# Three buffers for the split x, and another order for the loads and splits of the first groups, in a low-rank conditioned layer

## The chip, the core and the metric

One core of one Trainium2 chip runs the kernel. The metric is the device time of the whole program in microseconds (us), the median of several executions.

## The reference

Of a batch of 128 items, each has 64 rows of 256 features. Every item has a low-rank matrix `s` (256 x 16), used as both factors, and a conditioning vector.

```python
z1 = einsum('bfi,bir->bfr', x, s) / 256
z  = einsum('bfr,bor->bfo', z1, s) / 16
y  = einsum('bfi,oi->bfo', x, W) + fc_bias + z + cond[:, None, :]
out = x + gelu(y)            # erf form
```

## The kernel before

The batch is cut into 16 groups of 8 items (512 columns, the features on 128 partitions in two chunks). One packed array holds each group's x, v and u (the two layouts of `s`): 896 KB. All matmuls are float32r, so each operand is split into a rounded part (`_hi`) and a rest (`_lo`).

For a group g the steps are, by engine:

- ACT rounds x to `x_hi` (L298; in two chunks at L287 for groups 0 to 3) and v (L282) and u (L305). It also rounds the masked rank product (`round_z1`: L311 and L313), and applies gelu in PSUM (L318).
- DVE subtracts to get `x_lo` (L375; one chunk, L369, for the first groups), masks the rank product (`mask_z1`, L390), splits it (`split_z1`, L396 and L399) and adds x to the result (`add_residual`, L380). It also splits the bias (L425 to L433).
- POOL makes the rest of v (L233), of u (L238), and of the second x chunk of groups 2 and 3 (`split_x_last`, L243). In the trace's lines the rest of v is named `v_hl` and the rest of u `u_lo_bias`.
- PE does `ranks(g)` (8 matmuls, L489: x times v), `main(g)` (12 matmuls, L498: x times W) and `finish(g)` (4 matmuls of u_hi, L538, and 4 of u_lo with the bias rows, L543), in that rotation: from group 4 on, ranks(g), main(g), finish(g-1).
- SP issues all DMAs on one queue: loads in pieces (L150) for groups 0 to 3 and whole (L154) from group 4 on, two small DMAs of bias rows for each group (L159), and the stores (L164).

Every engine works its list in written order, and all waits are semaphores. The list of each engine is written out for groups 0 to 3 and is a loop from group 4 on. In that loop DVE does x_lo(g+1), mask(g), add(g-2), split_z1(g). There are two buffers of x_hi, x_lo, v and the rank product, three of the output, u and the z1 tiles. `split_x(g)` waits until ranks and main of group g-2 are done (`z1_done`, `main_done`). `finish(g)` waits for `split_z1(g)`, u's two parts and the bias rows. `ranks(g)` waits for x_lo(g) and the rest of v(g).

On SP the first wait stands behind the u pieces of groups 0 and 1: `bias_lo_ready`, which DVE gives when the bias is split, since the bias rows are DMAs from that tile.

Of the kernel before, what the change touches and what calls it, by code (L numbers as in the profile page):

```python
# [6 lines left out]
F32R = mybir.dt.float32r  # L7
ACT = mybir.ActivationFunctionType
ALU = mybir.AluOpType

P = 128
B, F, D, R = 128, 64, 256, 16
C = D // P
# [5 lines left out]
N = GB * F  # L19
# [7 lines left out]
WARM_UP = 13  # L27
LOOKAHEAD = 5
YBUFS = 3
UBUFS = 3  # L30
ZBUFS = 3


def low_rank_layer(nc, packed, wT, cond_fc_bias, out):
    with ExitStack() as ctx:
        def sb(name, shape, dtype):
            return ctx.enter_context(nc.sbuf_tensor(name, shape, dtype))
# [8 lines left out]
        w_raw = sb("w_raw", [P, C, D], F32)  # L46
        w_hi = sb("w_hi", [P, C, D], F32R)
        w_lo = sb("w_lo", [P, C, D], F32R)
        x_hi = [sb(f"x_hi{s}", [P, C, N], F32R) for s in range(2)]
        x_lo = [sb(f"x_lo{s}", [P, C, N], F32R) for s in range(2)]  # L50
        v_hl = [sb(f"v_hl{s}", [P, C * NQ, 2, QR], F32R) for s in range(2)]
        u_hi = [sb(f"u_hi{s}", [P, NQ, D], F32R) for s in range(UBUFS)]
        u_lo_bias = [sb(f"u_lo_bias{s}", [P, NQ, D], F32R) for s in range(UBUFS)]
# [61 lines left out]
        def x_of(g):  # L115
            return raw[:, g * IN_LEN:g * IN_LEN + X_LEN]
# [7 lines left out]
        def f32(ap):  # L124
            return ap.bitcast(F32)

        def flat(ap):
            return ap.rearrange("p c n -> p (c n)")
# [17 lines left out]
        @block.sync  # L146
        def _(sp):
            def load_piece(g, piece):
                at, n = PIECES[piece]
                sp.dma_start(raw[:, g * IN_LEN + at:g * IN_LEN + at + n],  # L150
                             packed[g, :, at:at + n]).then_inc(early[g][piece], 16)

            def load(g):
                sp.dma_start(raw[:, g * IN_LEN:(g + 1) * IN_LEN], packed[g]).then_inc(landed[g], 16)  # L154

            def load_bias_rows(g):
                for half in range(2):
                    at = QR + half * QB
                    sp.dma_start(f32(flat(u_lo_bias[g % UBUFS][at:at + QB, :, :])),  # L159
                                 f32(bias_hl[QB * g:QB * (g + 1), half, :])).then_inc(bias_rows[g % UBUFS], 16)  # L160

            def store(g):
                sp.wait_ge(added, g + 1)
                sp.dma_start(out[g], x_of(g)).then_inc(stored, 16)  # L164

            for c in range(C):
                load_piece(0, f"x{c}")
                sp.dma_start(w_raw[:, c, :], wT[:, c, :]).then_inc(w_landed[c], 16)  # L168
            load_piece(0, "v")
            sp.dma_start(cond_fc[:, :], cond_fc_bias).then_inc(cond_landed, 16)  # L170
            for g in (1, 2):
                for piece in ("x0", "x1", "v"):
                    load_piece(g, piece)
            for g in range(2):
                load_piece(g, "u")
            sp.wait_ge(bias_lo_ready, 1)
            load_bias_rows(0)
            for piece in ("x0", "x1", "v"):
                load_piece(3, piece)
            load_bias_rows(1)  # L180
            for g in (2, 3):
                load_piece(g, "u")
            load_bias_rows(2)
            for g in range(EARLY, LOOKAHEAD):
                load(g)

            for g in range(G - 2):
                if EARLY <= g + LOOKAHEAD < G:
                    load(g + LOOKAHEAD)
                if g + UBUFS < G:  # L190
                    sp.wait_ge(y_done, g + 1)
                    load_bias_rows(g + UBUFS)
                store(g)

            for o in range(C):
                cols = slice(o * N, (o + 1) * N)
                sp.wait_ge(chunk_added, o + 1)
                sp.dma_start(out[G - 2, :, cols], x_of(G - 2)[:, cols]).then_inc(part_stored, 16)
            for n, (q, o) in enumerate(LAST_PARTS):
                cols = last_cols(q, o)  # L200
                sp.wait_ge(part_added, n + 1)
                sp.dma_start(out[LAST, :, cols], x_of(LAST)[:, cols]).then_inc(part_stored, 16)
            sp.wait_ge(stored, 16 * (G - 2))
            sp.wait_ge(part_stored, 16 * (C + len(LAST_PARTS)))

        @block.gpsimd
        def _(pool):
# [28 lines left out]
            def split_u(g):  # L236
                pool.wait_ge(u_hi_ready, g + 1)
                nc.gpsimd.tensor_tensor(flat(u_lo_bias[g % UBUFS][0:QR, :, :]), u_of(g)[0:QR, :],  # L238
                                        flat(f32(u_hi[g % UBUFS][0:QR, :, :])), ALU.subtract).then_inc(u_lo_ready, 1)

            def split_x_last(g):
                pool.wait_ge(x_hi_ready, x_hi_count(g, 1))
                nc.gpsimd.tensor_tensor(x_lo[g % 2][:, 1, :], x_of(g)[:, N:2 * N],  # L243
                                        f32(x_hi[g % 2][:, 1, :]), ALU.subtract).then_inc(x_lo_last_ready, 1)

            for c in range(C):
                pool.wait_ge(w_hi_ready, c + 1)
# [4 lines left out]
            split_x_last(2)  # L252
            split_v(2)
            split_u(0)
            split_x_last(3)
            split_v(3)
            split_u(1)
            split_v(4)
            split_u(2)
            split_u(3)  # L260
            for g in range(4, LAST):
                split_v(g + 1)
# [4 lines left out]
        def _(act):  # L267
# [16 lines left out]

            def split_x_chunk(g, c):
                act.wait_ge(early[g][f"x{c}"], 16)
                nc.scalar.copy(x_hi[g % 2][:, c, :], x_of(g)[:, c * N:(c + 1) * N]).then_inc(x_hi_ready, 1)  # L287

            def split_x(g):
                if g >= 2:  # L290
                    act.wait_ge(z1_done, g - 1)
                    act.wait_ge(main_done, g - 1)
                if g < EARLY:
                    for c in range(C):
                        split_x_chunk(g, c)
                else:
                    act.wait_ge(landed[g], 16)
                    nc.scalar.copy(flat(x_hi[g % 2][:, :, :]), x_of(g)).then_inc(x_hi_ready, C)  # L298

            def split_u(g):  # L300
                if g < EARLY:
# [13 lines left out]
            def gelu(g):  # L315
                act.wait_ge(y_done, g + 1)
                y = py[g % YBUFS][:, :, :]
                nc.scalar.activation(y, y, ACT.Gelu).then_inc(gelu_done, 1)  # L318
# [8 lines left out]
            split_v(2)  # L327
            round_z1(0)
            split_u(0)
            split_x(3)  # L330
            split_v(3)
            round_z1(1)
            split_u(1)
            gelu(0)
            round_z1(2)
            split_x(4)
            split_v(4)
            gelu(1)
            split_u(2)
            round_z1(3)  # L340
            split_u(3)
            for g in range(4, LAST - 1):
                split_x(g + 1)
                split_v(g + 1)
# [18 lines left out]
        def _(dve):  # L363
            def split_x_chunk(g, c):
                if g == 0 and c == 0:
                    dve.wait_ge(first_x_hi, 1)
                else:
                    dve.wait_ge(x_hi_ready, x_hi_count(g, c))
                nc.vector.tensor_tensor(x_lo[g % 2][:, c, :], x_of(g)[:, c * N:(c + 1) * N],  # L369
                                        f32(x_hi[g % 2][:, c, :]), ALU.subtract).then_inc(x_lo_ready[c], 1)  # L370

            def split_x(g):

                dve.wait_ge(x_hi_ready, x_hi_count(g, C - 1))
                nc.vector.tensor_tensor(flat(x_lo[g % 2][:, :, :]), x_of(g), flat(f32(x_hi[g % 2][:, :, :])),  # L375
                                        ALU.subtract).then_inc(x_lo_ready[1], 1)

            def add_residual(g):
# [61 lines left out]
            mask_z1(1)  # L440
            split_x_chunk(3, 0)
            split_z1(1)
            add_residual(0)
            mask_z1(2)
            split_x(4)
            split_z1(2)
            add_residual(1)
# [18 lines left out]
        def _(pe):  # L466
# [8 lines left out]
            def ranks(g):  # L475

                for c in range(C):
                    wait_x_lo(g, c)
                pe.wait_ge(v_lo_ready, g + 1)
                if g >= 2:  # L480
                    pe.wait_ge(z1_split, g - 1)
                s = g % 2
                for q in range(NQ):
                    cols = slice(q * QN, (q + 1) * QN)
                    n = 0
                    for c in range(C):
                        for x in (x_hi, x_lo):
                            n += 1
                            last = nc.tensor.matmul(  # L489
                                pz[s][:, cols], v_hl[s][:, c * NQ + q, :, :].rearrange("p a r -> p (a r)"),  # L490
                                x[s][:, c, cols], start=n == 1, stop=n == 2 * C)
                last.then_inc(z1_done, 1)

            PASSES = (w_hi, x_hi), (w_hi, x_lo), (w_lo, x_hi)

            def main_pass(g, o, c, n, y, cols=slice(0, N)):
                w, x = PASSES[n]
                return nc.tensor.matmul(y, w[:, c, o * P:(o + 1) * P], x[g % 2][:, c, cols],  # L498
                                        start=(c, n) == (0, 0), stop=False, skip_group_check=True)

            def main_half(g, o):
# [140 lines left out]
```

## Time and profile before

| | us |
|---|---|
| median of 3 runs (92.76 to 92.91) | 92.83 |
| the profiled execution, whole program | 92.97 |
| its span, first to last instruction | 91.3 |
| PE busy | 80.3 |
| DVE busy | 76.1 |
| ACT busy | 65.7 |
| POOL busy | 40.0 |

Busy time is summed over the whole span. A row of the timeline has an instruction's start, its length, its engine and line, what it writes from what it reads, and in brackets how long the engine stood idle ahead of it and what ended that. A row of the chain of waits has a start, a length and what the end of the program was waiting for at that time.

### The profile page before, as it was taken

The numbers are of one execution on the slowest core, as the hardware profiler recorded it, in microseconds if no ns is written. First come the engines' busy times: TensorE is split into PE (matmuls) and PEld (weight loads), VectorE is DVE, ScalarE is ACT, GpSimd is POOL, SyncE is SP. The second block draws the span as 40 slices with busy tenths as digits, with TensorE's granted clock in tenths as the row PEclk, the third lists the DMA queues.
The fourth block names the chain that finished last, engine by engine and source line by source line (L and its number), as shares of the span: only waits on it lengthen the run. The fifth ranks groups of instructions, "written<-read, shape, count | busy, mean of one in ns | idle before, by whom it ended". The sixth has DMA issues, their size and how long they took to land.

```text
span 91.3 us, 1439 instructions
## 1 busy us (share of the span) xinstructions
PE 80.3 (88%) x473; PEld 68.9 (76%) x473; DVE 76.1 (83%) x96; ACT 65.7 (72%) x106; POOL 40.0 (44%) x47
## 2 busy tenths in 40 slices
PE   5869999989479959999999999999999999799810
PEld 3437678978268758989898989898989896799800
DVE  3675999770896699999999999999999999969920
ACT  6144976928809979797979797979797979739410
POOL 5436496940351480808080808080808086650000
PEclk9999999999999999999999999999999999999995
DMA  1799938889989909898999898989898606050594
GB/s 28 257 253 336 376 93 266 251 352 333 337 368 300 351 28 290 341 292 329 296 356 294 343 311 347 292 325 288 323 324 329 265 27 237 0 230 4 198 364 139
DMA packets 7545, 23.89 MB, mean 262 GB/s; under 512 B 945, under 2 KB 2225, under 8 KB 7537
## 3 DMA queue, kind: packets, MB, share of 16 engines
q1 hardware_dynamic: 7536, 23.79, 74.8%
q8 instruction: 4, 0.07, 0.3%
q14 instruction: 5, 0.03, 0.1%
HBM read 15.14 MB, written 8.39 MB: 258 GB/s over the span
## 4 chain that ended last, share of the span: by engine, by line
DVE 64%; DMA 10%; SPq 9%; ACT 6%; issue 4%; PE 2%; ACTq 0%
DVE x_lo L375 16%; DVE raw L380 16%; DVE pz L390 10%; DVE z_rest L396 9%; DVE z_hl L399 9%; DMA cond_fc<-cond_fc_bias 5%; DMA raw<-packed 5%; SPq L159 4%; SPq L150 4%; ACT x_hi L298 2%; PE py L498 2%; ACT z_hl L311 1%; DVE bias L425 1%; ACT py L318 1%; SPq L168 1%
## 5 line engine op out<-in xcount | busy, mean ns | idle before, releaser
L233 POOL TENSOR_TENSOR v_hl<-raw,v_hl 128x256 fp32r<-128x256 f32 x16 | 13.6, 850 | 32.4 <-DVE x_lo L375 29.3
L498 PE MATMUL py<-x_hi,w_hi 128*128 128x512 f32 (+1 forms) x68 | 25.1, 384 | 1.4 <-ACT w_hi L273 1.1
L498 PE MATMUL py<-x_lo,w_hi 128*128 128x512 f32 (+1 forms) x68 | 25.0, 383 | 0.1
L498 PE MATMUL py<-x_hi,w_lo 128*128 128x512 f32 (+1 forms) x68 | 24.7, 378 | 0.0
L238 POOL TENSOR_TENSOR u_lo_bias<-raw,u_hi 64x512 fp32r<-64x512 f32 x16 | 20.6, 1289 | 4.0 <-ACT u_hi L305 4.0
L311 ACT CAST z_hl<-pz 64x512 fp32r<-64x512 f32 x16 | 9.3, 581 | 13.5 <-DVE pz L390 13.5
L489 PE MATMUL pz<-x_hi,v_hl 128*128 128x256 f32 x64 | 16.2, 286 | 1.8 <-POOL v_hl L233 1.8
L380 DVE TENSOR_TENSOR raw<-py,raw 128x1024 f32<-128x1024 f32 x14 | 17.0, 1217 | 0.9 <-ACT py L318 0.7
L375 DVE TENSOR_TENSOR x_lo<-raw,x_hi 128x1024 fp32r<-128x1024 f32 x12 | 14.9, 1246 | 3.3 <-ACT x_hi L298 3.0
L489 PE MATMUL pz<-x_lo,v_hl 128*128 128x256 f32 x64 | 16.0, 283 | 0.0
L498 PEld LDWEIGHTS py<-x_hi,w_hi 128*128 128x128 f32 x68 | 12.6, 189 | 4.1 <-ACT x_hi L287 1.1
L318 ACT ACTIVATE py<-py 128x1024 f32<-128x1024 f32 x15 | 14.9, 999 | 0.0
L498 PEld LDWEIGHTS py<-x_hi,w_lo 128*128 128x128 f32 x68 | 12.7, 188 | 2.6 <-POOL w_lo L248 0.2
L498 PEld LDWEIGHTS py<-x_lo,w_hi 128*128 128x128 f32 x68 | 12.7, 189 | 2.5 <-DVE x_lo L369 0.8
L489 PEld LDWEIGHTS pz<-x_hi,v_hl 128*128 128x128 f32 x64 | 12.2, 191 | 2.8 <-issue 1.7
L396 DVE TENSOR_TENSOR z_rest<-pz,z_hl 64x512 f32<-64x512 f32 x16 | 10.9, 684 | 2.3 <-ACT z_hl L311 1.9
L298 ACT CAST x_hi<-raw 128x1024 fp32r<-128x1024 f32 x12 | 12.5, 1044 | 0.0
L538 PE MATMUL py<-z_hl,u_hi 128*128 128x256 f32 x64 | 10.7, 284 | 1.9 <-DVE z_hl L399 1.9
L489 PEld LDWEIGHTS pz<-x_lo,v_hl 128*128 128x128 f32 x64 | 12.3, 192 | 0.0
L538 PEld LDWEIGHTS py<-z_hl,u_hi 128*128 128x128 f32 x64 | 9.6, 189 | 3.2 <-DVE z_hl L399 2.3
L399 DVE TENSOR_TENSOR z_hl<-z_rest,pz 64x512 fp32r<-64x512 f32 x16 | 11.1, 692 | 0.6
L390 DVE TENSOR_TENSOR pz<-pz,mask 128x512 f32<-128x512 f32 x16 | 11.1, 697 | 0.4
(37 smaller groups left out, 78.0 us busy)
## 6 DMA issues: line engine op xcount, KB each, us to landing
raw<-packed SPq DMA_DIRECT2D x12, 896.0 KB, 7.0
outT<-raw SPq DMA_DIRECT2D x14, 512.0 KB, 3.9
raw<-packed SPq DMA_DIRECT2D x12, 256.0 KB, 4.1
raw<-packed SPq DMA_DIRECT2D x4, 128.0 KB, 4.5
u_lo_bias<-bias_hl SPq DMA_DIRECT2D x32, 8.0 KB
outT<-raw SPq DMA_DIRECT2D x2, 256.0 KB, 3.0
outT<-raw SPq DMA_DIRECT2D x4, 128.0 KB, 2.6
w_raw<-wT SPq DMA_DIRECT2D x2, 128.0 KB, 3.4
```

What stands on the lines that cost most here:

```text
L233: nc.gpsimd.tensor_tensor(v_hl[g % 2][:, :, 1, :], v_of(g).rearrange("p (a r) -> p a r", r=QR), f32(v_hl[g % 2][:, :, 0, :]), ALU.subtract ...
L238: nc.gpsimd.tensor_tensor(flat(u_lo_bias[g % UBUFS][0:QR, :, :]), u_of(g)[0:QR, :], flat(f32(u_hi[g % UBUFS][0:QR, :, :])), ALU.subtract). ...
L298: nc.scalar.copy(flat(x_hi[g % 2][:, :, :]), x_of(g)).then_inc(x_hi_ready, C)
L318: nc.scalar.activation(y, y, ACT.Gelu).then_inc(gelu_done, 1)
L375: nc.vector.tensor_tensor(flat(x_lo[g % 2][:, :, :]), x_of(g), flat(f32(x_hi[g % 2][:, :, :])), ALU.subtract).then_inc(x_lo_ready[1], 1)
L380: nc.vector.tensor_tensor(x_of(g), flat(py[g % YBUFS][:, :, :]), x_of(g), ALU.add).then_inc(added, 1)
L390: nc.vector.tensor_tensor(pz[g % 2][:, :], pz[g % 2][:, :], mask[:, :, :, :].rearrange("p q b f -> p (q b f)"), ALU.mult).then_inc(z1_mask ...
L396: nc.vector.tensor_tensor(z1_rest[g % 2][QR:P, :], pz[g % 2][0:QR, :], f32(z1_hl[g % ZBUFS][0:QR, :]), ALU.subtract).then_inc(z1_rest_read ...
L399: nc.vector.tensor_tensor(z1_hl[g % ZBUFS][QR:P, :], z1_rest[g % 2][QR:P, :], pz[g % 2][QR:P, :], ALU.add).then_inc(z1_split, 1)
L489: last = nc.tensor.matmul(pz[s][:, cols], v_hl[s][:, c * NQ + q, :, :].rearrange("p a r -> p (a r)"), x[s][:, c, cols], start=n == 1, stop ...
L498: return nc.tensor.matmul(y, w[:, c, o * P:(o + 1) * P], x[g % 2][:, c, cols], start=(c, n) == (0, 0), stop=False, skip_group_check=True)
L538: return nc.tensor.matmul(y, u_hi[g % UBUFS][:, q, o * P:(o + 1) * P], z1_hl[g % ZBUFS][:, q * QN:(q + 1) * QN], start=False, stop=False, ...
```

## The change

Five things change.

- x_hi and x_lo get three buffers, so `split_x(g)` waits for group g-3 where it waited for g-2.
- SP issues the three x and v pieces of group 3 ahead of the wait for the bias, and the bias rows of group 2 behind the whole load of group 4.
- ACT rounds u(1) and u(2) one place earlier each, x and v of group 4 ahead of the rank product of group 2, and u(3) ahead of the rank product of group 3.
- POOL splits u(1) ahead of the second x chunk of group 3, and u(2) ahead of v(4).
- DVE masks the rank product of group 2 ahead of the residual add of group 0.

```diff
+XBUFS = 3
...
-        x_hi = [sb(f"x_hi{s}", [P, C, N], F32R) for s in range(2)]
-        x_lo = [sb(f"x_lo{s}", [P, C, N], F32R) for s in range(2)]
+        x_hi = [sb(f"x_hi{s}", [P, C, N], F32R) for s in range(XBUFS)]
+        x_lo = [sb(f"x_lo{s}", [P, C, N], F32R) for s in range(XBUFS)]
...
             for g in range(2):
                 load_piece(g, "u")
-            sp.wait_ge(bias_lo_ready, 1)
-            load_bias_rows(0)
             for piece in ("x0", "x1", "v"):
                 load_piece(3, piece)
-            load_bias_rows(1)
+            sp.wait_ge(bias_lo_ready, 1)
+            for g in range(2):
+                load_bias_rows(g)
             for g in (2, 3):
                 load_piece(g, "u")
-            load_bias_rows(2)
             for g in range(EARLY, LOOKAHEAD):
                 load(g)
+            load_bias_rows(2)
...
             split_u(0)
+            split_u(1)
             split_x_last(3)
             split_v(3)
-            split_u(1)
+            split_u(2)
             split_v(4)
-            split_u(2)
             split_u(3)
...
             def split_x(g):
-                if g >= 2:
-                    act.wait_ge(z1_done, g - 1)
-                    act.wait_ge(main_done, g - 1)
+                if g >= XBUFS:
+                    act.wait_ge(z1_done, g - XBUFS + 1)
+                    act.wait_ge(main_done, g - XBUFS + 1)
...
             split_u(0)
+            split_u(1)
             split_x(3)
             split_v(3)
             round_z1(1)
-            split_u(1)
+            split_u(2)
             gelu(0)
-            round_z1(2)
             split_x(4)
             split_v(4)
+            round_z1(2)
             gelu(1)
-            split_u(2)
+            split_u(3)
             round_z1(3)
-            split_u(3)
...
             split_z1(1)
+            mask_z1(2)
             add_residual(0)
-            mask_z1(2)
             split_x(4)
             split_z1(2)
```

SP, from the x pieces of group 2 to the first whole loads. `raw<-packed` are loads (128x512: an x chunk or u; 128x256: v; 128x1792: a whole group), `u_lo_bias` with its buffer's number is a pair of bias rows. Before:

```order
L150 DMA raw<-packed 128x512 x2
L159 DMA u_lo_bias0<-bias_hl 4x512 x2
L150 DMA raw<-packed 128x512 x2
L150 DMA raw<-packed 128x256
L159 DMA u_lo_bias1<-bias_hl 4x512 x2
L150 DMA raw<-packed 128x512 x2
L159 DMA u_lo_bias2<-bias_hl 4x512 x2
L154 DMA raw<-packed 128x1792 x2
```

and changed:

```order
L151 DMA raw<-packed 128x512 x4
L151 DMA raw<-packed 128x256
L160 DMA u_lo_bias0<-bias_hl 4x512 x2
L160 DMA u_lo_bias1<-bias_hl 4x512 x2
L151 DMA raw<-packed 128x512 x2
L155 DMA raw<-packed 128x1792
L160 DMA u_lo_bias2<-bias_hl 4x512 x2
L155 DMA raw<-packed 128x1792
```

The load of group 4 has moved ahead of one bias pair, and group 3's three pieces (the last two of the x4 and the row behind it) ahead of the wait that stands at `u_lo_bias0`.

ACT, from the u of group 0 to the u of group 3 (the numbers are those of buffers: the x_hi of group 4 is `x_hi0` before, `x_hi1` after). Before:

```order
L305 CAST u_hi0<-raw 128x512
L287 CAST x_hi1<-raw 128x512 x2
L282 CAST v_hl1<-raw 128x4x64
L311 CAST z1_hl1<-pz1 64x512
L313 CAST z1_sel1<-z1_hl1 64x512
L305 CAST u_hi1<-raw 128x512
L318 ACTIVATE py0<-py0 128x1024
L311 CAST z1_hl2<-pz0 64x512
L313 CAST z1_sel2<-z1_hl2 64x512
L298 CAST x_hi0<-raw 128x1024
L282 CAST v_hl0<-raw 128x4x64
L318 ACTIVATE py1<-py1 128x1024
```

and changed:

```order
L306 CAST u_hi1<-raw 128x512
L288 CAST x_hi0<-raw 128x512 x2
L283 CAST v_hl1<-raw 128x4x64
L312 CAST z1_hl1<-pz1 64x512
L314 CAST z1_sel1<-z1_hl1 64x512
L306 CAST u_hi2<-raw 128x512
L319 ACTIVATE py0<-py0 128x1024
L299 CAST x_hi1<-raw 128x1024
L283 CAST v_hl0<-raw 128x4x64
L312 CAST z1_hl2<-pz0 64x512
L314 CAST z1_sel2<-z1_hl2 64x512
L319 ACTIVATE py1<-py1 128x1024
```

The x and v of group 4 now stand ahead of the two casts of group 2's rank product.

POOL, from the rest of u(0) on. Before:

```order
L238 TENSOR_TENSOR u_lo_bias0<-raw,u_hi0 64x512
L243 TENSOR_TENSOR x_lo1<-raw,x_hi1 128x512
L233 TENSOR_TENSOR v_hl1<-raw,v_hl1 128x4x64
L238 TENSOR_TENSOR u_lo_bias1<-raw,u_hi1 64x512
L233 TENSOR_TENSOR v_hl0<-raw,v_hl0 128x4x64
```

and changed:

```order
L239 TENSOR_TENSOR u_lo_bias0<-raw,u_hi0 64x512
L239 TENSOR_TENSOR u_lo_bias1<-raw,u_hi1 64x512
L244 TENSOR_TENSOR x_lo0<-raw,x_hi0 128x512
L234 TENSOR_TENSOR v_hl1<-raw,v_hl1 128x4x64
L239 TENSOR_TENSOR u_lo_bias2<-raw,u_hi2 64x512
```

The rest of u(1) now runs directly behind that of u(0), and the two splits that ranks(3) waits for come one place later.

## Rows read from the trace of the kernel before

**Rows 1.** The page, its part 1: busy time of each engine.

```profile
PE 80.3 (88%) x473; PEld 68.9 (76%) x473; DVE 76.1 (83%) x96; ACT 65.7 (72%) x106; POOL 40.0 (44%) x47
```

**Rows 2.** Timeline of PE: the four places where it starts after an idle time.

```profile
19.44 0.71 PE L543 MATMUL py<-z_sel,u_lo_bias 72*128 72x256 f32 x4 [0.39 <-issue]
...
25.73 0.74 PE L538 MATMUL py<-z_hl,u_hi 128*128 128x256 f32 x4 [1.87 <-DVE z_hl L399]
...
32.91 0.36 PE L489 MATMUL pz<-x_hi,v_hl 128*128 128x256 f32 x1 [1.11 <-POOL v_hl L233]
...
78.13 0.36 PE L489 MATMUL pz<-x_hi,v_hl 128*128 128x256 f32 x1 [0.71 <-POOL v_hl L233]
```

**Rows 3.** The chain of waits, from the load of group 4 on.

```profile
16.84 4.64 DMA raw<-packed
...
21.93 1.05 ACT x_hi L298
...
23.01 1.23 DVE x_lo L375
...
25.71 1.22 DVE raw L380
...
28.71 0.61 ACT u_hi L305
...
30.31 1.47 DVE x_lo L375
...
35.11 1.23 DVE x_lo L375
...
76.07 1.22 DVE x_lo L375
```

**Rows 4.** Timeline of SP's queue: DMA issues of the first groups.

```profile
3.76 3.90 SPq L150 DMA_DIRECT2D raw<-packed  x8
10.53 1.35 SPq L159 DMA_DIRECT2D u_lo_bias<-bias_hl  x2
11.92 1.38 SPq L150 DMA_DIRECT2D raw<-packed  x3
13.35 1.23 SPq L159 DMA_DIRECT2D u_lo_bias<-bias_hl  x2
14.62 0.92 SPq L150 DMA_DIRECT2D raw<-packed  x2
...
16.84 0.92 SPq L154 DMA_DIRECT2D raw<-packed  x2
```

**Rows 5.** Windows: stretch, length, granted clock, DMA share, GB/s.

```profile
7.70:9.10 1.40, 1.00 1.07 379
...
11.90:12.50 0.60, 1.00 0.03 10
```

**Rows 6.** All instructions of L154, the twelve whole loads: issue to landing.

```profile
DMA to landing us min/median/max: 4.6/7.0/9.4
```

**Rows 7.** Timeline of ACT and DVE: gelu(0), the add of group 0, the mask of group 2.

```profile
17.89 1.00 ACT L318 ACTIVATE py<-py 128x1024 f32<-128x1024 f32 x1
...
18.93 1.23 DVE L380 TENSOR_TENSOR raw<-py,raw 128x1024 f32<-128x1024 f32 x1 [0.67 <-ACT py L318]
...
20.07 0.69 DVE L390 TENSOR_TENSOR pz<-pz,mask 128x512 f32<-128x512 f32 x1
```

**Rows 8.** Timeline of POOL and DVE: splits that run beside each other, and one alone.

```profile
11.51 1.29 POOL L243 TENSOR_TENSOR x_lo<-raw,x_hi 128x512 fp32r<-128x512 f32 x1 [0.41 <-ACT x_hi L287]
...
12.18 1.17 DVE L369 TENSOR_TENSOR x_lo<-raw,x_hi 128x512 fp32r<-128x512 f32 x1
...
14.12 1.29 POOL L238 TENSOR_TENSOR u_lo_bias<-raw,u_hi 64x512 fp32r<-64x512 f32 x1 [0.17 <-ACT u_hi L305]
...
15.55 0.69 DVE L369 TENSOR_TENSOR x_lo<-raw,x_hi 128x512 fp32r<-128x512 f32 x1
...
29.40 1.29 POOL L238 TENSOR_TENSOR u_lo_bias<-raw,u_hi 64x512 fp32r<-64x512 f32 x1 [3.07 <-ACT u_hi L305]
```

More of the change, by code:

```diff
@@ L242, in split_x_last @@
                 pool.wait_ge(x_hi_ready, x_hi_count(g, 1))
-                nc.gpsimd.tensor_tensor(x_lo[g % 2][:, 1, :], x_of(g)[:, N:2 * N],
-                                        f32(x_hi[g % 2][:, 1, :]), ALU.subtract).then_inc(x_lo_last_ready, 1)
+                nc.gpsimd.tensor_tensor(x_lo[g % XBUFS][:, 1, :], x_of(g)[:, N:2 * N],
+                                        f32(x_hi[g % XBUFS][:, 1, :]), ALU.subtract).then_inc(x_lo_last_ready, 1)
             for c in range(C):
@@ L286, in split_x_chunk @@
                 act.wait_ge(early[g][f"x{c}"], 16)
-                nc.scalar.copy(x_hi[g % 2][:, c, :], x_of(g)[:, c * N:(c + 1) * N]).then_inc(x_hi_ready, 1)
+                nc.scalar.copy(x_hi[g % XBUFS][:, c, :], x_of(g)[:, c * N:(c + 1) * N]).then_inc(x_hi_ready, 1)
             def split_x(g):
-                if g >= 2:
-                    act.wait_ge(z1_done, g - 1)
-                    act.wait_ge(main_done, g - 1)
+                if g >= XBUFS:
+                    act.wait_ge(z1_done, g - XBUFS + 1)
+                    act.wait_ge(main_done, g - XBUFS + 1)
                 if g < EARLY:
@@ L297, in split_x @@
                     act.wait_ge(landed[g], 16)
-                    nc.scalar.copy(flat(x_hi[g % 2][:, :, :]), x_of(g)).then_inc(x_hi_ready, C)
+                    nc.scalar.copy(flat(x_hi[g % XBUFS][:, :, :]), x_of(g)).then_inc(x_hi_ready, C)
             def split_u(g):
@@ L368, in split_x_chunk @@
                     dve.wait_ge(x_hi_ready, x_hi_count(g, c))
-                nc.vector.tensor_tensor(x_lo[g % 2][:, c, :], x_of(g)[:, c * N:(c + 1) * N],
-                                        f32(x_hi[g % 2][:, c, :]), ALU.subtract).then_inc(x_lo_ready[c], 1)
+                nc.vector.tensor_tensor(x_lo[g % XBUFS][:, c, :], x_of(g)[:, c * N:(c + 1) * N],
+                                        f32(x_hi[g % XBUFS][:, c, :]), ALU.subtract).then_inc(x_lo_ready[c], 1)
             def split_x(g):
                 dve.wait_ge(x_hi_ready, x_hi_count(g, C - 1))
-                nc.vector.tensor_tensor(flat(x_lo[g % 2][:, :, :]), x_of(g), flat(f32(x_hi[g % 2][:, :, :])),
+                nc.vector.tensor_tensor(flat(x_lo[g % XBUFS][:, :, :]), x_of(g), flat(f32(x_hi[g % XBUFS][:, :, :])),
                                         ALU.subtract).then_inc(x_lo_ready[1], 1)
@@ L490, in ranks @@
                                 pz[s][:, cols], v_hl[s][:, c * NQ + q, :, :].rearrange("p a r -> p (a r)"),
-                                x[s][:, c, cols], start=n == 1, stop=n == 2 * C)
+                                x[g % XBUFS][:, c, cols], start=n == 1, stop=n == 2 * C)
                 last.then_inc(z1_done, 1)
@@ L497, in main_pass @@
                 w, x = PASSES[n]
-                return nc.tensor.matmul(y, w[:, c, o * P:(o + 1) * P], x[g % 2][:, c, cols],
+                return nc.tensor.matmul(y, w[:, c, o * P:(o + 1) * P], x[g % XBUFS][:, c, cols],
                                         start=(c, n) == (0, 0), stop=False, skip_group_check=True)
```

## The prediction

> **What bounds the kernel now.** I read the page's busy times first: PE is busy for 88% of the span and DVE for 83% [rows 1], so neither alone explains the time. The timeline of PE comes next. From group 5's ranks at 32.91 to group 15's at 78.13 PE goes without a stop, and the one idle time that ends that stretch is 0.71 us [rows 2]. DVE is as full there: its x_lo split returns at 35.11 and, nine groups later, at 76.07, so one group costs 40.96 / 9 = 4.55 us [rows 3]. This stretch is a rigid block. The change alters no instruction of it, only the buffer wait ahead of x_hi, which ends no idle time there; so the block can only begin earlier or later as a whole.
>
> What can move is its beginning. Ahead of 32.91 PE stands idle at three places that matter: 0.39 us in finish(1), 1.87 us ahead of finish(2), and 1.11 us ahead of ranks(5) [rows 2]. The last two hang on DVE, and the chain of waits says why: the whole load of group 4 is issued at 16.84 and lands 4.64 us later, at 21.48; ACT rounds it at 21.93, DVE makes x_lo(4) at 23.01, and only behind that, in DVE's written order, come split_z1(2), the add of group 1 at 25.71 and, through ACT, x_lo(5) at 30.31 [rows 3]. The block begins when x_lo(5) ends, at 30.31 + 1.47 = 31.78; PE follows 1.13 us later, at 32.91.
>
> **SP.** Its first 14 issues are done at 3.76 + 3.90 = 7.66, then it waits for the bias until 10.53 [rows 4]. Group 3's three pieces cost 13.35 - 11.92 = 1.43 us of issue [rows 4]; they now lie wholly in that wait (done at about 9.1). A bias pair costs 14.62 - 13.35 = 1.27 us [rows 4], and one pair moves from ahead of the load of group 4 to behind it. So that load is issued at 16.84 - 1.43 - 1.27 = 14.14. The DMA engines can take it: they are full at 379 GB/s from 7.70 to 9.10, but move 10 GB/s from 11.90 to 12.50, while SP's queue is only just filling again [rows 5]. Group 3's 640 KB fill that hole. With the 4.64 us of [rows 3] the load lands at 18.78. The pieces of u(2) and u(3) are now issued directly ahead of it, where a pair of 1.27 us stood between; if all of that came back as delay it would land at 20.05. The far bound is the longest landing of any whole load, 9.4 us [rows 6]: 23.54. I take 18.8, since the row is this very load with the same pieces ahead of it, and 9.4 belongs to loads with others queued ahead.
>
> **ACT.** x_hi(4) now stands ahead of round_z1(2). The u cast behind round_z1(1) is u(2) and not u(1), of the same length, so gelu(0) still ends at about 17.89 + 1.00 = 18.89 [rows 7]. x_hi(4) runs from 18.9 to 19.95 with its 1.05 us [rows 3]. The third x buffer costs and gives nothing here: the cast of group 4 was held back by the load and by ACT's own order, with the buffer long free, and in the block ACT has no wait of that kind on the chain. Its price is zero; nothing covers for it, as no instruction is added.
>
> **POOL and DVE.** This is the place that costs. u_lo(1) now starts directly behind u_lo(0), at 14.12 + 1.29 = 15.41, and runs 1.29 us to 16.70 [rows 8]. DVE wants x_lo of group 3's first chunk at 15.55, where it ran alone in 0.69 us [rows 8]. The same split beside a POOL split took 1.17 us from 12.18, that is to 13.35, 0.55 us after POOL's end at 12.80 [rows 8]. So it will end at 16.70 + 0.55 = 17.25 instead of 16.24. I price it so; the bounds are no delay (0.69 us) and a full wait.
>
> From there by DVE's list: split_z1(1) takes what split_z1(2) takes, 25.71 - 23.01 - 1.23 = 1.47 us [rows 3], to 18.72. Group 2's mask is next and takes 0.69 [rows 7], to 19.41; its input, ranks(2), is done by then. The add of group 0 no longer waits for gelu(0) at all and takes 1.23 [rows 7], to 20.64. x_lo(4) finds its x_hi ready since 19.95. From the start of x_lo(4) to the add of group 1 is 25.71 - 23.01 = 2.70 us [rows 3], so that add starts at 20.66 + 2.70 = 23.36, **2.35 us earlier**.
>
> From the add of group 1 to the end of x_lo(5) two pieces fall away. The u(3) cast of 0.61 us at 28.71 [rows 3], which stood between the z1 casts and x_hi(5), now lies earlier, behind gelu(1). And x_lo(5) took 1.47 us beside a POOL split that had begun at 29.40 [rows 8]; that split goes earlier with its cast, so it takes 1.23 like the next one [rows 3], 0.24 less. So x_lo(5) ends 2.35 + 0.61 + 0.24 = **3.20 us earlier**, at 28.58, and ranks(5) starts at 29.71.
>
> PE must be ready for that. Its finish(1) begins at about 18.75, and its second half no longer waits for u_lo(1), so it is done earlier than before (19.44 + 0.71) [rows 2]. POOL's two splits for ranks(3) come one place later, but POOL had idle time there. The 1.87 us ahead of finish(2) go, and of the 1.11 us some remain, as DVE still sets the beginning of the block.
>
> By the Trainium skill ("SBUF — State Buffer", section Who interferes with whom) a VectorE instruction with two SBUF inputs and a GpSimd instruction that reads SBUF exclude each other, and the later one blocks until the first ends. If the DVE split then still needed its whole 0.69 us it would end at 17.39, and the sum would be 3.06 us. That speaks against moving u_lo(1) there; the row's 0.55 us after POOL's end goes with the rule but for a small part of the length.
>
> **The sum.** The profiled execution took 92.97 us; less 3.2 it is 89.77. It lies 0.14 us above the median of 92.83, so the predicted median is **89.6 us**. Without any delay of the x_lo split it would be about 89.4; with the load landing at 20.05 instead of 18.8, x_hi(4) would end 0.5 us after DVE wants it, and the time is 90.1. Where PE and DVE meet at the end (0.71 us of idle at 78.13 [rows 2]) the same two splits on POOL and DVE meet again, and a shift may turn that either way by up to its own size.
>
> **Rivals.**
>
> *The load of group 4 lands late.* x_hi(4) may start as late as 20.66 - 1.05 = 19.6 without cost. Past that, each microsecond is one of the end. For: u(2), u(3) and the load now follow without a gap, and the queue holds group 3 as well. Against: the hole at 11.90. For a landing at 20.5 to 21.5 the time is 90.5 to 91.5.
>
> *The change doesn't do what it says.* Loads are limited by the DMA engines and not by their issue, and the load lands at 21.48 as before. Then 1.9 us of the 3.2 are lost and the time is 91.5. Against it speaks the hole [rows 5].
>
> *Slower, by ACT's new order.* round_z1(2) now stands behind x_hi(4), so PE's finish(2) hangs on the landing of group 4 by two ways, ACT's and DVE's. The point at which it costs more than the change gives is a landing at 19.6 + 3.2 = 22.8, 8.7 us after issue. The longest landing of a whole load is 9.4 us [rows 6]; with that, 23.54, the time is 89.6 + 3.9 = 93.5. Against: the median is 7.0 and the shortest, this very load, 4.6 [rows 6].
>
> *More than forecast.* The 0.71 us ahead of ranks(15) go as well, because POOL's split of v there starts clear of DVE's: 88.9.
>
> **Chances.** Forecast (89.0 to 90.2) 0.58; late load (90.2 to 91.3) 0.18; as late as before or later, yet faster (91.3 to 92.6) 0.07; better than 89.0 0.06; no change 0.03; slower 0.08. About 0.2% (0.19 us) is what a measurement of this kernel can tell from no change. So faster 0.89, same 0.03, slower 0.08. The range is 88.8 to 91.3: it takes in the first two cases and most of the better one, some 8 in 10; the forecast's own range is 89.0 to 90.2.
>
> **What would show it.** Right: SP issues the load of group 4 near 14.1 and it lands near 18.8; x_hi(4) runs at 18.9; the DVE split of group 3 lengthens to some 1.7 us at 15.55; the add of group 1 starts near 23.4, finish(2) has no wait of its own, and ranks(5) starts near 29.7, with a distance of 45.2 us from there to ranks(15), as before. Wrong: ACT's x_hi(4) waits for a DMA beyond 19.6; PE waits in finish(1) or ranks(3) for POOL; the load of group 6, which is not issued earlier than before as it follows the store of group 0, makes ACT wait inside the block; or the block itself takes longer than before.

## The result and the profile after

The changed kernel takes **91.92 us** (median of 8, 91.53 to 92.33) where the kernel before takes 92.88 (8 executions); the ratio is 0.9889, interval 0.9864 to 0.9914. Ratios and their intervals use only the executions within 1.5% of the fastest of their kernel, while medians are over all of them. The interval lies clear of 1, so the change is faster, but by 0.96 us (1.1%) and not by 3.2: the forecast of 89.6 us was wrong, and the time lies outside the range of 88.8 to 91.3. The profiled execution took 91.88 us, 1.09 less than that of before (92.97).

The page's busy line of the changed kernel answers to [rows 1]:

```profile
PE 81.1 (90%) x473; PEld 69.7 (77%) x473; DVE 78.2 (87%) x96; ACT 65.6 (73%) x106; POOL 40.6 (45%) x47
```

The timeline of PE answers to [rows 2]: the places where it starts after idle time, up to the end of the block.

```profile
20.12 0.75 PE L539 MATMUL py<-z_hl,u_hi 128*128 128x256 f32 x4 [1.48 <-DVE z_hl L400]
25.40 0.74 PE L539 MATMUL py<-z_hl,u_hi 128*128 128x256 f32 x4 [0.28 <-DVE z_hl L400]
31.85 0.36 PE L490 MATMUL pz<-x_hi,v_hl 128*128 128x256 f32 x1 [0.57 <-POOL v_hl L234]
77.05 0.36 PE L490 MATMUL pz<-x_hi,v_hl 128*128 128x256 f32 x1 [0.69 <-POOL v_hl L234]
```

From 31.85 to 77.05 are 45.20 us; before it was 45.22. The block only moved, by 1.06 us. The wait ahead of finish(2) shrank from 1.87 to 0.28, but finish(1) has a new one of 1.48.

The chain of waits, as in [rows 3]:

```profile
14.27 7.23 DMA raw<-packed
21.60 1.06 ACT x_hi L299
22.68 1.23 DVE x_lo L376
25.38 1.23 DVE raw L381
29.46 1.23 DVE x_lo L376
```

The load of group 4 is issued 2.57 us earlier than before and lands at 21.50, where it landed at 21.48. x_lo(4) starts only 0.33 us earlier. Behind that, from the add of group 1 to the end of x_lo(5), the chain takes 5.31 us, and 6.07 before: 0.76 less. 0.33 and 0.76 are the 1.09 us of the result.

SP's queue, as in [rows 4], has the issues where they were forecast:

```profile
10.67 2.60 SPq L160 DMA_DIRECT2D u_lo_bias<-bias_hl  x4
13.31 0.92 SPq L151 DMA_DIRECT2D raw<-packed  x2
14.27 0.43 SPq L155 DMA_DIRECT2D raw<-packed  x1
```

Directly ahead of the load of group 4 stand the two u pieces. In the kernel before, a bias pair stood between them and the load; it is this line of SP's timeline of before:

```profile
15.57 1.23 SPq L159 DMA_DIRECT2D u_lo_bias<-bias_hl  x2
```

The timeline of POOL and DVE, as in [rows 8], shows the second surprise:

```profile
14.27 2.54 POOL L239 TENSOR_TENSOR u_lo_bias<-raw,u_hi 64x512 fp32r<-64x512 f32 x2 [0.17 <-ACT u_hi L306]
15.69 2.93 DVE L370 TENSOR_TENSOR x_lo<-raw,x_hi 128x512 fp32r<-128x512 f32 x1
16.78 1.29 POOL L244 TENSOR_TENSOR x_lo<-raw,x_hi 128x512 fp32r<-128x512 f32 x1
```

The DVE split ends at 18.62, 0.55 us after the end of POOL's x split (16.78 + 1.29 = 18.07). The split that it met, that of u(1), had ended at 16.82; POOL's next one went ahead of it.

So two losses lie over each other. Had the load been in time, DVE would have begun x_lo(4) when the add of group 0 let it, at about 22.05; had the split not been blocked, DVE would have waited for x_hi(4) until 22.65 all the same.

### The profile page after: what moved, and what is told of

It reads as the page before. It is cut to its first block, busy times and chain, and to the rows that moved or that the text cites. A ratio compares the mean times of both kernels' runs of the same rounds, so it can differ in the third digit from the quotient of the medians.

```text
span 90.2 us, 1438 instructions
## 1 busy us (share of the span) xinstructions
PE 81.1 (90%) x473; PEld 69.7 (77%) x473; DVE 78.2 (87%) x96; ACT 65.6 (73%) x106; POOL 40.6 (45%) x47
## 4 chain that ended last, share of the span: by engine, by line
DVE 65%; DMA 13%; SPq 6%; ACT 6%; issue 3%; PE 2%; ACTq 0%
DVE raw L381 16%; DVE x_lo L376 16%; DVE pz L391 10%; DVE z_rest L397 9%; DVE z_hl L400 9%; DMA raw<-packed 8%; DMA cond_fc<-cond_fc_bias 5%; SPq L160 3%; SPq L151 2%; ACT x_hi L299 2%; PE py L499 2%; ACT z_hl L312 1%; DVE bias L426 1%; ACT py L319 1%; SPq L169 1%
## 5 line engine op out<-in xcount | busy, mean ns | idle before, releaser
L234 POOL TENSOR_TENSOR v_hl<-raw,v_hl 128x256 fp32r<-128x256 f32 x16 | 14.1, 879 | 33.6 <-DVE x_lo L376 30.6
L499 PE MATMUL py<-x_hi,w_hi 128*128 128x512 f32 (+1 forms) x68 | 25.6, 392 | 0.6 <-ACT w_hi L274 0.3
L499 PE MATMUL py<-x_lo,w_hi 128*128 128x512 f32 (+1 forms) x68 | 25.5, 389 | 0.1
```

The costliest lines, as they stand in the source:

```text
L234: nc.gpsimd.tensor_tensor(v_hl[g % 2][:, :, 1, :], v_of(g).rearrange("p (a r) -> p a r", r=QR), f32(v_hl[g % 2][:, :, 0, :]), ALU.subtract ...
```

## The experiments

The first four ran together on one chip (before: 93.07 us there). **e1** puts POOL's order back at one place.

```diff
             split_u(0)
-            split_u(1)
             split_x_last(3)
             split_v(3)
+            split_u(1)
             split_u(2)
```

> The changed kernel with POOL's order put back at one place: the rest of u(1) again behind the second x chunk and the v of group 3. In the changed kernel the DVE split of group 3's first chunk took 2.93 us and the load of group 4 let x_hi(4) start only at 21.60, with x_lo(4) at 22.68, 0.63 us after DVE was free. Load theory (the landing sets the start of x_lo(4), the blocked split lies beneath it): the split is back at about 0.7 us, finish(1) loses its 1.48 us wait, x_lo(4) still starts near 22.7, the time stays at 91.7 to 92.0 us. Blocking theory (the split blocked by POOL is the main loss): x_lo(4) starts near 20.7 to 21.5 and the time is 90.0 to 90.9 us.

91.51 us, ratio 0.9831 (0.9797 to 0.9866). The timeline of ACT and DVE in e1:

```profile
14.70 1.03 DVE L370 TENSOR_TENSOR x_lo<-raw,x_hi 128x512 fp32r<-128x512 f32 x1
21.27 1.05 ACT L299 CAST x_hi<-raw 128x1024 fp32r<-128x1024 f32 x1 [3.21 <-DMA raw<-packed]
22.35 1.22 DVE L376 TENSOR_TENSOR x_lo<-raw,x_hi 128x1024 fp32r<-128x1024 f32 x1 [2.46 <-ACT x_hi L299]
```

The split is short, DVE is free 2.46 us too early, and waits for the load, which took 7.3 us. The load theory holds; the time is a little under its numbers (0.2 us).

**e2** puts SP's order back and leaves the rest as changed.

> The changed kernel with SP's order of the kernel before; ACT, POOL, DVE and the three buffers as changed. The load of group 4 is issued near 16.9 again instead of 14.3. If the earlier issue brought the landing nothing (21.48 in both kernels): it lands near 21.5, x_lo(4) starts near 22.7, time 91.7 to 92.1 us, the whole gain being that of the other orders. If the earlier issue did bring something that the other orders ate up: landing near 23 or later and 92.7 to 93.7 us.

92.03 us, ratio 0.9872 (0.9835 to 0.9909): the same as the changed kernel's 0.9889. The load is issued at 16.72, lands 4.7 us later, at 21.4, and x_lo(4) starts at 22.60. In the changed kernel the earlier issue brought nothing.

**e3** issues the u pieces of groups 2 and 3 ahead of the wait as well.

```diff
             for piece in ("x0", "x1", "v"):
                 load_piece(3, piece)
+            for g in (2, 3):
+                load_piece(g, "u")
             sp.wait_ge(bias_lo_ready, 1)
             for g in range(2):
                 load_bias_rows(g)
-            for g in (2, 3):
-                load_piece(g, "u")
```

> The changed kernel with the u pieces of groups 2 and 3 also issued ahead of the wait for the bias, so that only two pairs of bias rows stand between them and the load of group 4. Queue theory (the load is late because the u pieces, restarted after a hole, stand directly ahead): the load is issued near 13.3 and lands by 20 or earlier, x_lo(4) is then held by DVE alone (about 22.0) and the time is 91.1 to 91.5 us. If the load itself is slow whatever stands ahead: landing still near 21, 91.7 to 92.0 us. The bias rows of group 0 queue behind more data; if they land after 16.9, finish(0) waits and the time rises by that.

90.79 us, in two clusters (89.39 and 89.88; 90.67 to 91.00), a little under the numbers of the queue theory. The ratio is 0.966 (0.9601 to 0.972), from 89.39, 89.88 and 90.67 alone. The timeline of DVE and ACT in the profiled execution (90.97 us):

```profile
15.70 2.76 DVE L370 TENSOR_TENSOR x_lo<-raw,x_hi 128x512 fp32r<-128x512 f32 x1
18.75 1.04 ACT L299 CAST x_hi<-raw 128x1024 fp32r<-128x1024 f32 x1 [0.17 <-DMA raw<-packed]
21.80 1.22 DVE L376 TENSOR_TENSOR x_lo<-raw,x_hi 128x1024 fp32r<-128x1024 f32 x1
```

The load is issued at 13.16 and lands 5.5 us later, at 18.7. x_hi(4) is done at 19.79, but DVE, held up by the blocked split, begins x_lo(4) only at 21.80. The queue theory holds. That the lower cluster are executions in which DVE was not blocked is likely, but no trace of one was taken.

**e4** is both edits.

> The changes of the two kernels e1 and e3 together. If the landing of group 4 and the split blocked by POOL are the two losses of the forecast, each hiding the other: neither alone gives more than 0.6 us, both together bring x_lo(4) to about 20.7 and the time to 89.6 to 90.3 us. If only one of the two is real, this equals the better of e1 and e3.

**89.45 us**, ratio 0.9638 (0.9589 to 0.9687), against 91.51 and 90.79 for each edit alone. The timeline of SP, DVE and ACT in e4:

```profile
13.27 0.44 SPq L155 DMA_DIRECT2D raw<-packed  x1
14.61 1.10 DVE L370 TENSOR_TENSOR x_lo<-raw,x_hi 128x512 fp32r<-128x512 f32 x1
18.66 1.05 ACT L299 CAST x_hi<-raw 128x1024 fp32r<-128x1024 f32 x1 [0.68 <-DMA raw<-packed]
19.81 1.32 DVE L376 TENSOR_TENSOR x_lo<-raw,x_hi 128x1024 fp32r<-128x1024 f32 x1
```

By the ratios alone e4 (0.9638) can't be told from e3 (0.966), whose lower cluster is as fast. What shows the two losses are the traces: x_lo(4) starts at 22.68 in the changed kernel, 22.35 with the split mended (e1), 21.80 with the load mended and the split blocked (e3), and 19.81 with both (e4). Each loss alone costs 2.0 to 2.5 us there, both together 2.9: each hid most of the other.

**e5** and **e6** ask why the load was late. e5 puts the bias rows of group 2 behind both whole loads; e6 puts the load of group 4 ahead of the u pieces.

> The changed kernel with the bias rows of group 2 behind the whole loads of groups 4 and 5, so that no small DMA stands behind the load of group 4 (it landed 7.2 us after its issue in the changed kernel). If that pair slows the load's rows: it lands 5.5 us after issue or earlier, by 19.8, x_lo(4) is then held by DVE alone at about 22.0 and the time is 91.1 to 91.4 us. If what stands ahead of the load decides (u pieces after a hole in the queue): still about 7 us, time 91.6 to 92.1 us.

92.61 us, ratio 0.981 (0.9634 to 0.9986), on a chip where the kernel before took 94.6; the time can't be told from that of the changed kernel. The load lands 7.9 us after its issue with no small pair behind it, so that pair is not what makes it late.

> The changed kernel with the load of group 4 ahead of the u pieces of groups 2 and 3; it is issued near 13.3. Queue theory (the u pieces ahead cost it their data time): it lands 4.6 to 5.5 us after issue, by 18.8; the u pieces land behind it, so ACT's cast of u(2), which stands ahead of gelu(0) and x_hi(4), waits to about 19 to 20 and the time does not fall below 91.0 us. If a whole load after a hole is slow whatever stands ahead: 7 us after issue, landing 20.3 or later.

91.28 us, ratio 0.9686 (0.9588 to 0.9784). The load, issued at 13.55, lands 4.8 us later, at 18.35. ACT's u(2) cast then waits for its piece to 19.12, as expected. So the load is not slow by itself: what stands ahead of it matters. The windows of the changed kernel (length, granted clock, DMA share, GB/s):

```profile
12.00:13.00 1.00, 1.00 1.00 369
13.00:14.50 1.50, 1.00 0.35 113
15.00:16.50 1.50, 1.00 0.96 356
16.50:18.00 1.50, 1.00 0.98 268
18.00:19.50 1.50, 1.00 0.71 199
```

and three of them in e6, with the load first:

```profile
13.00:14.50 1.50, 1.00 0.44 150
16.50:18.00 1.50, 1.00 0.98 397
18.00:19.50 1.50, 1.00 1.10 417
```

In the changed kernel the hole has only moved, from 12 to 13.5, behind the four bias issues; the u pieces fill the engines until 16.5, and the load that follows them moves at 268 and 199 GB/s. In e4 there is no hole (391 GB/s from 13.00 to 14.50) and the load lands after 5.3 us. A hole alone doesn't make the load slow, as e6 has the same one.

All the traces taken together give a spread. The load of group 4 took 4.6 and 4.7 us with a bias pair between the u pieces and it (the kernel before and e2), 4.8 ahead of them (e6), 5.2 to 6.7 with no hole (e3, e4 and all the later versions of e4), and 7.1 to 7.9 directly behind the u pieces and a hole (the changed kernel, e1, e5, e9). The packet records show where that time goes: a row of a whole load (7168 bytes) takes 0.27 us as a rule, but ahead of the landing 4 to 11 rows took over 1 us (1.4 to 2.0 at most) in the last of these four cases, 1 to 8 where there was no hole, and none in the first two. What makes these rows slow isn't settled.

**e7** and, beside e4 on one chip, **e11** give e4 two x buffers (`XBUFS = 2`); **e10** is e4 again, beside e11.

> The kernel e4 (POOL's order put back, u pieces ahead of the wait) with two buffers of x_hi and x_lo instead of three. Forecast's term (the third buffer gives nothing, the casts are held by loads and ACT's order): the same as e4, 89.1 to 89.9 us. If the third buffer is what lets x_hi(4) start at 18.7: later by up to 1 us, 90.0 to 90.6 us.

> The kernel e4 again, beside the changed kernel on one chip. Two losses that hide each other: 2.0 to 2.6 us under the changed kernel, ratio to the kernel before 0.960 to 0.970. If its first result was the chip's: under 1 us.

> The kernel e4 with two buffers of x_hi and x_lo, beside e4 on one chip. If the third buffer gives nothing: within 0.4 us of e4. If it lets x_hi(4) start: 0.5 us or more above e4, and in the profile x_hi(4) starts behind the end of group 2's main and not at its load's landing.

e11 took 89.88 us, ratio 0.9642 (0.9591 to 0.9692); e10 beside it 89.71, ratio 0.9629 (0.9582 to 0.9675). The third buffer gives nothing that can be told: in e11 x_hi(4) starts at 18.68, 0.1 us behind its load's landing. e7 took 90.16 us (ratio 0.9596, 0.948 to 0.9712), on the chip of e5 and e6 and with no e4 beside it. That time lies in the range of "the third buffer lets x_hi(4) start", but its trace doesn't bear that out: x_hi(4) starts at 19.89, 0.1 us behind a landing that took 6.7 us. **e8** moves the rest of u(1) in e4 between POOL's second x chunk and the v of group 3:

> The kernel e4 with POOL's rest of u(1) between the second x chunk and the v of group 3. In e4 the one idle time of PE behind 18 us is 0.52 us in finish(1), where it waits for the rest of u(1). If PE alone bounds e4 now: that wait goes, ranks(3) waits a little for the rest of v(3), and the time falls by 0.2 to 0.5 us to 88.9 to 89.3 us. If DVE's chain still sets it: no difference to e4 (89.1 to 89.7 us). The DVE split of group 3's first chunk stands beside POOL's second x chunk in both.

89.86 us, ratio 0.9522 (0.9387 to 0.9658), no clear difference to e4, which didn't run on that chip; PE still waits 0.54 us in finish(1), for DVE. **e9** is the changed kernel again, beside e10.

> The changed kernel itself, beside the next three on one chip. 91.5 to 92.3 us where the kernel before takes 92.8 to 93.1, in proportion on a slower chip (ratio 0.985 to 0.993). In its profile the DVE split of group 3's first chunk takes 2.8 us or more and the load of group 4 lands 6.5 us or more after its issue, if both are lasting and not chance of one execution.

91.88 us, ratio 0.9851 (0.9812 to 0.9891), 2.2 us above e10. The load lands after 7.1 us; the DVE split takes 3.88 us, which shows how it is passed over. The timeline of POOL and DVE in e9:

```profile
14.49 2.53 POOL L239 TENSOR_TENSOR u_lo_bias<-raw,u_hi 64x512 fp32r<-64x512 f32 x2
14.95 3.88 DVE L370 TENSOR_TENSOR x_lo<-raw,x_hi 128x512 fp32r<-128x512 f32 x1
16.99 1.29 POOL L244 TENSOR_TENSOR x_lo<-raw,x_hi 128x512 fp32r<-128x512 f32 x1
18.25 1.16 POOL L234 TENSOR_TENSOR v_hl<-raw,v_hl 128x256 fp32r<-128x256 f32 x1
```

DVE met the first of three POOL splits in a row (the first line holds two), and went 0.55 us past the end of the third (18.28).

**e12** puts the u(3) cast of e4 back.

> The kernel e4 with ACT's cast of u(3) put back behind the rank product of group 3. The forecast took 0.61 us for taking it out of the way of x_hi(5), and 0.24 us for the POOL split that runs with it. If DVE's chain sets the beginning of the block also in e4: 0.5 to 0.9 us above e4. If PE, which in e4 has one idle time of 0.52 us behind 18 us, sets it: 0 to 0.3 us above e4.

90.88 us, ratio 0.9732 (0.969 to 0.9773), 1.17 over e10 and more than any theory gave. Its profile had the DVE split at 3.32 us though POOL's order was the old one: POOL's next two splits were ready and went first again. In e10 and e11 POOL's next split also followed without a pause, and there DVE went first. That split's input was done 0.22 and 0.14 us before POOL came free, in e12 0.33; what decides between the two engines isn't settled. So the price was not clean. **e13** takes the chance away, with one wait ahead of POOL's second x chunk in e4:

```diff
             split_u(0)
+            pool.wait_ge(x_lo_ready[0], 4)
             split_x_last(3)
```

> The kernel e4 with one wait more: POOL starts the second x chunk of group 3 only when DVE has done the first (x_lo_ready[0] at 4). In five of five profiles of the changed kernel's POOL order the DVE split took 2.8 to 3.9 us, with the order put back 1.0 to 1.3 us in five of six and 3.32 us in one, where POOL's next split was ready and went first. If that chance makes part of the spread of e4: the split takes at most 1.3 us, and the time is 89.1 to 89.6 us with less spread, 0.1 to 0.5 us under e4. If the chance is without weight: like e4, 89.4 to 89.8 us.

89.90 us, ratio 0.962 (0.9565 to 0.9676), the split at 1.07 us. The six executions span 0.81 us (e4 and e10: 1.3), but by its ratio the time is that of e4: the chance costs e4 little. What still differs between the traces is the landing: after 5.3 us in e4 and 5.7 in e10, which took 89.09 and 89.23 in the profiled executions, and after 6.7, 6.2 and 6.5 in e7, e8 and e13, which took 90.1 to 90.2. **e14** is e13 with the u(3) cast back, **e15** e13 with DVE's mask of group 2 behind the add again.

> The kernel e13 with ACT's cast of u(3) put back behind the rank product of group 3: the price of that cast without the chance of a blocked split, which fell into e12's profile. By the rows (0.52 us from cast to cast, 0.25 us of x_lo(5) beside POOL's split): 0.6 to 0.9 us above e13. If PE and not DVE sets the beginning of the block there: 0 to 0.3 us.

90.76 us, ratio 0.9735 (0.9671 to 0.9798), **0.86 over e13**. The timeline of DVE and ACT in e14 shows both parts of it:

```profile
23.47 1.23 DVE L382 TENSOR_TENSOR raw<-py,raw 128x1024 f32<-128x1024 f32 x1
26.47 0.62 ACT L307 CAST u_hi<-raw 128x512 fp32r<-128x512 f32 x1
28.08 1.47 DVE L377 TENSOR_TENSOR x_lo<-raw,x_hi 128x1024 fp32r<-128x1024 f32 x1 [0.72 <-ACT x_hi L300]
```

From the add of group 1 to the end of x_lo(5) are 6.08 us, as in the kernel before; in e13 it is 5.31.

> The kernel e13 with DVE's mask of group 2 put back behind the add of group 0. The mask then ends about 1.2 us later, near 19.8, and the rank product's cast on ACT follows x_hi(4) and v(4), near 20.0, anyway; x_lo(4) starts when both are done in either order. Forecast's view (the swap takes the wait for gelu(0) away): 0.3 us or more above e13. If the swap is worth nothing once x_hi(4) stands ahead of the rank product: within 0.25 us of e13.

89.79 us, ratio 0.9612 (0.9561 to 0.9663), 0.11 under e13, within the spread: the swap is worth nothing that can be told here. No version tried is clearly better than e4.

## Why the prediction was wrong, point by point

- **The block** was right: 45.2 us in the kernel before, the changed one and e4 alike, and the end moved with its beginning.
- **SP's issue** was right: 14.27 for 14.14, with group 3's pieces inside the wait.
- **The landing failed.** The step was "I take 18.8, since the row is this very load with the same pieces ahead of it". They were not the same: in that row a bias pair stood between the u pieces and the load. With the u pieces directly ahead it took 7.23 us and not 4.64; ahead of them 4.8 (e6). The bound of 20.05 was too low as well, since it added only the shift of the u pieces' issue and left the speed of the row as it was. Alone this costs x_hi(4) ending at 22.65 instead of 19.95.
- **The blocked split failed.** The step was that it "will end at 16.70 + 0.55 = 17.25". The mechanism was named and the tail of 0.55 us measured again (18.62 - 18.07), but the split was passed over by a second POOL split. In the five profiles with the changed POOL order and SP's order of the change, e3, e5, e6 or e9, the split took 2.76 to 3.88 us. With POOL's older order in e1, e4, e7, e10, e11 and e12 it took 1.03 to 1.26 us in five, 3.32 in one. In e2, with the changed POOL order and SP's older one, it took 0.69: it began at 15.23, just ahead of POOL's split of u(1) at 15.24, and that one then took 1.83 us for 1.29. PE's finish(1), which was to be done earlier than before, waited 1.48 us for DVE behind the blocked split.
- By the Trainium skill ("SBUF — State Buffer", section Who interferes with whom) the later of the two instructions blocks until the first ends. The traces agree that they exclude each other, and show that the waiting one need not be next: DVE waited through two POOL splits in the changed kernel and three in e9 (2.93 and 3.88 us). The estimate of 3.06 us from that rule counted one wait, as my own sum did.
- **u(3) and x_lo(5)**: 0.61 + 0.24 = 0.85 us were forecast, e14's median is 0.86 over e13's, and the chain shows 0.76 in the changed kernel and 0.77 between e13 and e14. The first part is 0.52 and not 0.61, as the next cast starts 0.52 us behind the start of u(3)'s (26.47 and 26.99 in e14). This term is most of the gain that there is.
- **The third buffer** at zero was right (e11). **The mask ahead of the add**, which the sum used to keep DVE from waiting for gelu(0), shows no worth in e15's time. The starts of x_lo(4) in e13 and e15 (20.89 and 20.42) don't compare like with like, as the load landed 0.8 us apart.
- **The rival nearest to the result** was that the load lands as before, with 91.5 us. Its time was 0.4 us off, and its reason, that the DMA engines and not the issue set the landing, isn't borne out: their share was 0.35 from 13 to 14.5, and in e6 the same engines moved load and pieces at 397 and 417 GB/s where the changed kernel had 268 and 199. The rival on the slower side needed a landing of 22.8 and didn't come.
- **A sum beside the forecast** was off: with no delay of the split, gelu(0)'s end at 18.89 and the add of 1.23 us would still hold x_lo(4) to about 20.1, 0.5 us earlier than 20.66, which gives 89.1 and not 89.4.

With both failed steps mended, e4 and e10 took 89.45 and 89.71 us, about what the forecast had given the change itself. They come to it by another way, though: their split is delayed less than forecast, and their u pieces are issued ahead of the wait.

## What to carry to other kernels

Here a load that was issued 2.57 us earlier landed no earlier until the pieces ahead of it were issued earlier too, or put behind it: look for the hole in the DMA share and ask which issue ends it. A landing time read from a row holds for the queue as it stood then; copy the pieces ahead of it before you copy the number. And where two engines exclude each other, price not only the instruction that is met but also those that stand ready behind it on the other engine; two such losses on one path hide each other, so mend them together before judging either.

## What was not expected of the hardware

DVE's split of two SBUF operands was passed over by one or two more of POOL's: 2.76 to 3.88 us for work that takes 0.69 alone. Which goes first turned on small shifts: x_lo(2)'s first chunk was blocked in the kernel before (1.17 us at 12.18, POOL's x split having begun at 11.51), but not in e4 (0.67 us at 11.37, POOL's beginning at 11.65), with the orders of POOL and DVE up to there the same.

The load of group 4 (896 KB) landed 4.6 to 7.9 us after its issue over the traces: 4.8 us ahead of two u pieces, 7.1 to 7.9 directly behind them and a hole. Even with one order of SP, that of e4, it took 5.2 to 6.7.
